# Token embedding ahead of the first norm: beta sums reduced in three parts, Sqrt used once behind the beta products, row sum and moments multiplied inside the second tile

**Profile.** How to read it: one execution, slowest core, us unless ns; L and a number is a source line. 1 busy time by engine, 2 the same in 40 slices (tenths; PEclk the granted TensorE clock), 3 DMA queues, 4 the chain that set the end, 5 groups by cost and what they waited for, 6 DMA issues and landing times.

```text
span 364.4 us, 7005 instructions
## 1 busy us (share of the span) xinstructions
PE 332.0 (91%) x2652; PEld 258.3 (71%) x2664; DVE 189.4 (52%) x512; ACT 139.9 (38%) x285; POOL 89.4 (25%) x120
## 2 busy tenths in 40 slices
PE   4999988789887999989988888989999999999996
PEld 2999874457663345455666655758999999999995
DVE  3785798685762253257989542664213422521125
ACT  3999221874331122136882533331212222121230
POOL 4199707000005131102014020004223323222110
PEclk9999999996999799999999999998999999999999
DMA  7954249943969999443029994021199999999414
GB/s 225 393 102 109 41 137 276 293 111 100 244 182 257 241 271 256 113 102 94 0 61 260 282 254 122 0 75 47 43 269 276 273 274 277 258 245 244 107 31 127
DMA packets 32051, 64.43 MB, mean 177 GB/s; under 512 B 10897, under 2 KB 17298, under 8 KB 32018
## 3 DMA queue, kind: packets, MB, share of 16 engines
q1 hardware_dynamic: 29810, 59.23, 62.0%
q0 software_dynamic: 1920, 4.56, 4.8%
q10 hardware_dynamic: 288, 0.20, 0.2%
HBM read 59.31 MB, written 4.65 MB: 176 GB/s over the span
## 4 chain that ended last, share of the span: by engine, by line
PE 64%; DVE 18%; POOL 6%; ACT 5%; issue 3%; DMA 2%; SPq 1%; DVEq 0%
PE ps L1835 12%; PE ps L1860 9%; PE ps L1847 7%; PE ps L1926 4%; PE ps L1578 4%; PE ps L1959 3%; PE ps L1643 3%; PE ps L1934 2%; DMA wall<-in_w_sh 2%; PE ps L1649 2%; PE ps L1812 2%; POOL tot L103 1%; DVE mask_off L1149 1%; PE ps L2137 1%; DVE pre L1186 1%
## 5 line engine op out<-in xcount | busy, mean ns | idle before, releaser
L656 POOL DMA_INDIRECT xg<-token_x,src_id x22 | 21.4, 972 | 125.8 <-DVE src_id L1313 79.7
L1342 DVE TENSOR_TENSOR ht<-sg,ps 128x384 f32<-128x384 f32 (+1 forms) x48 | 23.8, 509 | 51.4 <-ACT sg L873 49.6
L1835 PE MATMUL ps<-xgt,wup 128*128 128x128 f32 x384 | 47.3, 282 | 0.0
L1578 PE MATMUL ps<-busy 128*128 128x512 bf16 x147 | 42.1, 396 | 5.7 <-POOL ident L566 4.5
L1835 PEld LDWEIGHTS ps<-xgt,wup 128*128 128x128 f32 x384 | 46.5, 198 | 0.4 <-issue 0.4
L1586 PE MATMUL ps<-weff,xp 128*128 128x193 f32 x240 | 39.9, 327 | 0.5 <-ACT xp L715 0.5
L873 ACT ACTIVATE sg<-ps 128x384 f32<-128x384 f32 (+1 forms) x48 | 21.0, 454 | 50.0 <-PE ps L1847 34.3
L1586 PEld LDWEIGHTS ps<-weff,xp 128*128 128x128 f32 x240 | 39.2, 190 | 1.1 <-DVE weff L1008 1.1
L1860 PE MATMUL ps<-wdn,ht 128*128 128x192 f32 x192 | 35.2, 334 | 0.0
L663 POOL DMA_INDIRECT token_y<-ysb,row_id x20 | 19.7, 987 | 54.8 <-ACT ysb L880 54.5
L1860 PEld LDWEIGHTS ps<-wdn,ht 128*128 128x128 f32 x192 | 30.8, 190 | 1.8
(11 more groups left out here) (352 smaller groups left out, 583.9 us busy)
## 6 DMA issues: line engine op xcount, KB each, us to landing
wup<-in_m_w SPq DMA_DIRECT2D x16, 576.0 KB, 7.1
wup<-in_m_w SPq DMA_DIRECT2D x48, 192.0 KB, 8.2
wdn<-in_m_w SPq DMA_DIRECT2D x16, 576.0 KB, 10.9
wup<-in_m_w SPq DMA_DIRECT2D x13, 384.0 KB, 7.7
wup<-in_m_w SPq DMA_DIRECT2D x39, 128.0 KB, 8.1
wdn<-in_m_w SPq DMA_DIRECT2D x13, 384.0 KB, 9.4
xw<-in_xw SPq DMA_DIRECT2D x2, 784.0 KB, 11.2
wall<-in_w_sh SPq DMA_DIRECT2D x2, 768.0 KB, 9.4
```

Of the source, the lines that this page charges most:

```text
L656: g.indirect_dma_start(xg[:, j, :], None, token_x[m], bass.IndirectOffsetOnAxis(ap=src_id[:, j:j + 1], axis=0))\
L1342: v.tensor_tensor(ht[:, j % 2, s, 0:half], sg[:, s, 0:half], ups, ALU.mult)\
L1578: mm(ps[:, bank, :], busy[:, 0:P], busy[:], start=True, stop=True)
L1835: mm(ps[:, 2 * s + g, c * P:c * P + P], up[:, col:col + P], xgt[:, 0, j * P:j * P + P], start=(c == 0), stop=False)
```

**Timings so far.**

- median of 3 runs: 369.59 us (369.41 to 371.18)
- span of the profiled execution: 364.4 us
- busy in the span: PE 332.0 (91%), PEld 258.3 (71%), DVE 189.4 (52%), ACT 139.9 (38%), POOL 89.4 (25%)
- chain that ended last: PE 64%, DVE 18%, POOL 6%, ACT 5%, issue 3%, DMA 2%
- 34 to 42 us: busy PE, DVE, ACT, POOL: 7.59, 7.12, 2.53, 6.74 us
- 42 to 58 us: busy PE, DVE, ACT, POOL: 14.19, 11.64, 5.19, 4.37 us

**Reference program.**

```python
def _L0_tok_ref(x, ln_gamma, ln_beta, W, b):
    parts = [x] + [_shift2d(x, HALF * s[2], HALF * s[0]) for s in shifts]
    ...
    mu = patches.mean(axis=-1, keepdims=True)
    var = patches.var(axis=-1, keepdims=True)
    xn = (patches - mu) * jax.lax.rsqrt(var + LN_EPS) * ln_gamma + ln_beta
    return jnp.einsum('bnp,dp->bnd', xn, W) + b
...
h = _L0_tok_ref(x, ...)                       # 576 tokens x 192, from patches of 3840 values
h = h + _L0_attn_ref(_layernorm(h, axis=-1), ...)
```

**Change tried.** The second reduction of VectorE (pieces 16 to 29) becomes two (16 to 23, and 24 to 29), each waiting for its own beta products only; the bias is added before the third part is. ScalarE runs a Sqrt on a constant right behind the beta products, and copies s1 and s2 from two PSUM banks, each when it is there, with 192 columns each. TensorE multiplies the row sum and the moments after four of the eight chunks of the second tile, and the beta sums after six of the eight; before, the moments came ahead of that tile and both sums behind it.

```diff
-        acc = sb("acc", [P, 2, D], scope=arena)
+        acc = sb("acc", [P, 3, D], scope=arena)
...
+            act.wait_ge(S["g_const"], N_FIRST)
+            a.activation(root[:], eps_t[:], ACT.Sqrt)
             act.wait_ge(S["p_ht"], 1)
             a.copy(s1row[LAST:LAST + 1, :], ps[LAST:LAST + 1, TILE_BANK[TT - 1], 0:D]).then_inc(S["a_s1"], 1)
+            act.wait_ge(S["p_st"], 1)
+            a.copy(s12[:, 0, :], ps[:, 3, 0:D]).then_inc(S["a_s12"], 1)
             act.wait_ge(S["p_st"], 3)
-            a.copy(s12[:].rearrange("p s d -> p (s d)"), ps[:, 3, 0:2 * D]).then_inc(S["a_s12"], 1)
+            a.copy(s12[:, 1, :], ps[:, 0, 0:D]).then_inc(S["a_s12"], 1)
...
-            for i, part in enumerate((slice(0, 16), slice(16, NALL))):
+            for i, part in enumerate((slice(0, 16), slice(16, NCH), slice(NCH, NALL))):
                 dve.wait_ge(S["a_beta"], part.stop)
                 v.tensor_reduce(acc[:, i, :], wall[:, part].rearrange("p c d -> p d c"), AX.X, ALU.add)\
                     .then_inc(S["v_acc"], 1)
             dve.wait_ge(S["v_acc"], 2)
             v.tensor_tensor(acc[:, 0, :], acc[:, 0, :], acc[:, 1, :], ALU.add).then_inc(S["v_acc"], 1)
-            dve.wait_ge(S["v_acc"], 3)
             dve.wait_ge(S["d_att"], N_ATT)
+            dve.wait_ge(S["v_acc"], 4)
             v.tensor_tensor(acc[0:1, 0, :], acc[0:1, 0, :], tok_b[:], ALU.add).then_inc(S["v_acc"], 1)
-
-            dve.wait_ge(S["p_st"], 1)
+            dve.wait_ge(S["v_acc"], 5)
+            v.tensor_tensor(acc[:, 0, :], acc[:, 0, :], acc[:, 2, :], ALU.add).then_inc(S["v_acc"], 1)
+
+            dve.wait_ge(S["p_st"], 2)
             link(v.tensor_copy(mom[:], ps[:, 2, 0:TT]))
...
                 link(v.scalar_tensor_tensor(out=h[:, t, :], in0=s12[:, 0, :], scalar=negmu[:, t:t + 1],
                                             in1=ps[:, TILE_BANK[t], 0:D], op0=ALU.mult, op1=ALU.add))
+                if i == 0:
+                    dve.wait_ge(S["a_s12"], 2)
...
+            def token_moments():
+
+                pe.wait_ge(S["a_s1"], 1)
+                mm(ps[:, 3, 0:D], ones[LAST:LAST + 1, :], s1row[LAST:LAST + 1, :], start=True, stop=True)\
+                    .then_inc(S["p_st"], 1)
+                pe.wait_ge(S["g_sq"], SUMS + 2)
+                for u in range(TT):
+                    ins = mm(ps[:, 2, u:u + 1], tot[:, u * P:u * P + P], inv_k[:], start=True, stop=True)
+                ins.then_inc(S["p_st"], 1)
+
+            def beta_sums():
+
+                pe.wait_ge(S["v_acc"], 6)
+                mm(ps[:, 0, 0:D], ones[:], acc[:, 0, :], start=True, stop=True).then_inc(S["p_st"], 1)
+
             for i, t in enumerate(ORDER):
                 for n in range(NCH - 8, NCH):
                     ins = chunk(n, t)
+                    if (i, n) == (1, NCH - 5):
+                        token_moments()
+                    if (i, n) == (1, NCH - 3):
+                        beta_sums()
                 ins.then_inc(S["p_ht"], 1)
-                if i == 0:
-                    pe.wait_ge(S["g_sq"], SUMS + 2)
-                    for u in range(TT):
-                        ins = mm(ps[:, 2, u:u + 1], tot[:, u * P:u * P + P], inv_k[:], start=True, stop=True)
-                    ins.then_inc(S["p_st"], 1)
-                if i == 1:
-                    pe.wait_ge(S["a_s1"], 1)
-                    mm(ps[:, 3, 0:D], ones[LAST:LAST + 1, :], s1row[LAST:LAST + 1, :], start=True, stop=True)\
-                        .then_inc(S["p_st"], 1)
-                    pe.wait_ge(S["v_acc"], 4)
-                    mm(ps[:, 3, D:2 * D], ones[:], acc[:, 0, :], start=True, stop=True)\
-                        .then_inc(S["p_st"], 1)
```

**Predicted.** A serial chain to the first Sqrt, then VectorE's walk, was taken to bound the end: 1.1 + 0.17 + 1.28 = 2.5 us earlier, 2.15 passing TensorE, 2.2 taken to the end, giving 367.4 us, range 366.5 to 369.2.

**After the run.** The kernel now needs 0.65% less time.

The changed kernel takes 367.65 us (median of 20 runs, 363.56 to 373.36) against 369.50 us (20 runs, 365.41 to 374.60). The ratio is 0.9935, with a 95% interval of 0.9909 to 0.9961: 2.4 us less, between 1.4 and 3.4. All ratios here leave out executions more than 1.5% above the fastest one of their kernel, which the medians and the ranges keep.

The account below looks back on a forecast made before the run.

Parts of the forecast that it names:

- VectorE's walk over the five tiles: Behind the first Sqrt: VectorE takes the five tiles without a gap, 2.4 us each, starting 2.5 us earlier.
- the sums' matmul: TensorE, second tile: after passes, row sum and moments, the beta sums end at 41.7 us, against 42.8.
- expert weights: Behind the routing: weights hardly appear on the chain, so 2.2 us was taken to reach the end.
- The first Sqrt: ScalarE, end of the serial chain: starts 1.1 + 0.17 + 1.28 = 2.5 us earlier.
- TensorE's order and its fill matmuls: TensorE up to the last transposes: they come at 55.0 instead of 57.16 us, so 2.15 us pass on.
- the wait for GpSimd: TensorE's own order: it gains only the 0.41 us it waited for GpSimd.
- a pair of transposes with six fills: TensorE's last transposes: fills run without a gap, 1.46 + 1.73 + 1.73 us from about 50.1 to 55.0 us.
- The 2.2 us taken to the end: Whole kernel: of the 2.5 us at the first Sqrt and 2.15 us past TensorE, 2.2 us reach the end.
- The row's copy: ScalarE behind the moved table load: slips to 37.8 us, still ahead of its use at about 38.7.
- The sums were forecast ready: VectorE's beta sums: parts end near 39.1 us, and three additions of 0.36 put the sums at 40.3 us.
- The 5.4 us of VectorE behind the norm: The 5.39 us operation ends with GpSimd's clears and additions, released by the last xn, 2.5 us earlier.
- The way to fail that the prediction named: Attention: TensorE granted a lower clock for longer, 4 us more at matmuls, about 371.5 us; slower had chance 0.05.

**Why the prediction came out right, and which of its terms were off.**

**The main cause.** The prediction gave 367.4 us and a fall of 2.2 us. The time falls by 2.4 us (ratio 0.9935, 0.9909 to 0.9961) because the serial chain from the end of TensorE's first finished tile to the last normalised tile is 2.8 us shorter: 19.4 us in the profile before, 16.6 after. All of it is won ahead of the first Sqrt on a variance, which starts 7.3 us behind that tile before and 4.4 us behind it after. VectorE's walk over the five tiles behind it stays at 2.4 us a tile.

**What the 2.9 us ahead of the first Sqrt are made of.** The table load: putting it back alone made the distance 5.8 us, so it is worth 1.4 us (1.28 for the load). The sums and TensorE's order: the other 1.5 us, 0.41 of it a wait of TensorE for GpSimd. With VectorE's sums in two parts again and all else changed, TensorE stood still for 0.83 us and the distance was 5.5 us; with the sums' matmul moved behind the tile as well it did not stand still, and the distance was 5.4 us. So 1.0 to 1.1 us of this depend on the third part, where the first tile ends early (37.7 and 37.0 us in these two).

The pieces depend on that end. With the early load alone in the kernel before, the tile ended at 37.6 instead of 37.3 us, TensorE did not wait for GpSimd, and the distance was 5.5 us where 6.0 was expected; against such an execution the whole change gains 2.5 us, by an estimate from these numbers (7.3 - 0.4 - 4.4), and not 2.9. And in the profile after, the tile ended at 38.45 and TensorE asked for the sums at 42.09 us. In two parts they would have stood there at 41.9 to 42.0, by an estimate from the 5.6 to 5.7 us that two parts took elsewhere from the last beta product on (36.28 us here): in that execution TensorE's order without the third part would have been enough.

The Trainium skill, in "ScalarE: Activation LUTs", section "What ACT_TABLE_LOAD costs", gives about 1283 ns for a load and about 1380 ns of drain with every switch. The trace agrees with the load, at 1.28 us. It shows no drain: with four loads and four small activations added on the chain, the first Sqrt came 6.0 us later behind the first finished tile (10.4 for 4.4), 1.5 us for each pair of a load (1.28) and its activation (0.20). The measurement decides.

**Does what is saved there reach the end?** The prediction said that it does, since expert weights hardly appear on the chain of waits. The conclusion held, the reason was thin. In the profile after, TensorE waits 2.7 us for weights late in the first experts, where it waited 0.8 us before; that looks as if the saving were given back there. It is not. The last weights are asked for only behind the routing, and that request moves with all that lies ahead of it. The test was to lengthen the chain by 5.9 us with four table loads: the median rose by 5.7 us over the changed kernel's, and the waits for weights were no shorter, 3.2 and 0.7 us. Had the weights been the limit, they would have shrunk and 3 to 4 us would have arrived; the ratio of 1.0132 (1.0077 to 1.0187) to the kernel before excludes that.

**Terms by their sizes.** The first Sqrt was forecast 2.5 us earlier; by its distance from the first finished tile it came 2.9 us earlier. The prediction had the sums' matmul end 4.4 us behind that tile, and it ended 4.1 behind. The forecast that was off most is that TensorE's order and its fill matmuls would let only 2.15 us pass. It had the first transposes gain only the 0.41 us of the wait for GpSimd; against the first finished tile they started 0.7 us earlier (13.15 us before, 12.5 after). And it took 1.73 us for a pair of transposes with six fills, as measured before, where TensorE had idled ahead of each pair; back to back, pair and fills took 1.51 us after, and the first pairs with their four fills 1.30 instead of 1.46. So TensorE's last transposes started 2.75 us earlier against the first finished tile (19.8 us before, 17.1 after), with no idle time ahead of them: the fills and VectorE end together, and the fills cost nothing. The 2.2 us taken to the end was therefore low for the chain up to the last xn, and within the measured interval for the time.

**Other steps.** The row's copy was to slip behind the table load, still ahead of its use. It did so in the profile with the early load alone (37.89 us, the tile having ended at 37.6); in the profile after, the tile itself ended at 38.45 and the load cost nothing. The sums were forecast ready at 40.3 us and were at 40.31. The 5.4 us of VectorE behind the norm, which ends with GpSimd's clears and additions, moved with the last xn: the operation that it releases on ScalarE started at 62.68 instead of 64.32 us, 1.64 us earlier, as did the last xn (55.08 for 56.73).

**Why the two profiles show only 1.3 us.** 2.8 us are won on the chain. The execution after lost 1.1 us ahead of it, where its first matmuls ran longer (6 passes from 8 to 10 us against 10), and 0.6 us between the norm and the routing, where TensorE was granted 0.70 of its clock from 70 to 75 us against 1.00; 0.2 us came back in the first experts. The code of these stages is the same in both kernels, and the other executions spread there as well: 37.0 to 39.9 us to the first finished tile, 49.2 to 50.6 us from the last xn to the routing, and 62 to 65 us through the first experts.

**The way to fail that the prediction named.** It was a lower clock of TensorE in attention, shifted against the other engines, at a price of 4 us for which it gave no working. Something of the kind is there: the mean granted clock from 65 to 90 us was 0.86 before and 0.80 after, and the way from the last xn to the routing took 0.6 us longer. It may be more than chance. In all six profiles whose last xn started at 56.4 us or before, the clock fell to 0.50 behind TensorE's standstill of 2.3 us in attention, and that way took 49.9 to 50.6 us; in the two whose last xn started at 56.7 us or later it stayed at 1.00, with 49.2 and 49.3 us. No run decides whether the earlier start brings the fall. If it does, 0.6 us of the 2.8 are lost again in attention and 2.2 are left, which lies within the measured 1.4 to 3.4 us as 2.8 does; the forecast of 2.2 us to the end would then owe its closeness to two errors against each other, a chain gain put too low and a loss in attention left out of the sum.

**What stays open.** The times of the parts alone have intervals as wide as the parts: 0.9988 (0.9950 to 1.0026) with the early load alone, 0.9971 (0.9935 to 1.0008) with all but the early load. The split of the 2.9 us is shown by the traces, one execution of each kernel, and not by the times.

**What to carry to other kernels.**

Where several small results meet ahead of a serial walk, list for each the time at which it could be ready and the time at which it is asked for; a table load, a wait for the last of several sums and a copy in one piece each add their whole length, and all can be put behind work that runs anyway. Slip small matmuls into a long run of others where their inputs are already there, since a standstill in that run may cost more than its own length (0.83 us of it went with a stretch longer by 1.9 us here, in one execution). And compare two profiles of a kernel whose times spread by several microseconds by distances between landmarks, never by positions: here 1.3 us of span hid 2.8 us of chain.

**What the runs showed of the hardware that was not expected.**

- The same standstill is not always followed by a lower clock. TensorE stood still for 2.1 to 2.3 us in attention in all eight profiles; behind it the granted clock was 0.50 for about 3 us in six of them and 1.00 in two.
- Behind a standstill of 0.83 us in a busy run of matmuls TensorE's granted clock fell to 0.50 (1.2 GHz) for a little over 3 us, and 52 passes took 10.35 instead of 8.68 us. In the kernel before, a standstill of 0.41 us had no such effect. With the gap filled by two more chunks the clock stayed at 1.00. One execution each; that the standstill brings the fall was not shown a second time.
- The first matmuls start at different times and run at different speeds in executions of the same code. They started between 8.0 and 9.3 us, and from 9.5 to 10 us three of their passes fit in two of the executions, four in one and five in the rest, while the granted clock reads 1.00. There were 4 to 12 passes from 8 to 10 us in the eight profiles, and the first finished tile ended between 37.0 and 39.9 us.
